# A decoder layer on eight cores: value weights on GpSimd, cross-attention copies reordered, one masked output basis, and the ffn tile by tile

### What does this kernel compute?

```python
def b_splines(x, grid):                       # 8 cubic bases per feature, grid step 0.4
    bases = ((x >= grid[:, :-1]) & (x < grid[:, 1:]))
    for k in range(1, 4): ...                 # Cox-de Boor recursion
def kan_linear(x, base_w, spline_w, spline_scaler):
    base = silu(x) @ base_w.T
    sw = spline_w * spline_scaler[..., None]
    return base + b_splines(x).reshape(n, -1) @ sw.reshape(out_f, -1).T

# x: 256 x 128 per core, 16 heads of 8
# 1. self attention, causal; v weighted three ways
new_attn = resid_gain * attn + skip_gain * eye - centre_gain * uniform
x = x + (new_attn @ v) @ cproj_w              # on layernorm(x)
# 2. cross attention on (layernorm(x), ctx, ctx)
qkv = kan_linear(concat(q, k, v))             # 384 -> 384
context = softmax(rope(q) @ rope(k).T / sqrt(8) + mask) @ v
x = x + kan_linear(context, out_base_w, out_spline_w, out_scaler)
# 3. ffn, int weights / 127
x = x + (silu(n @ wg.T) * (n @ wu.T)) @ wd.T  # n = layernorm(x)
```

### Which lines change?

Four parts. (a) attn_w and ctx_t are loaded ahead of the scalers and splines, the three value weights are multiplied by GpSimd instead of VectorE, and one warm-up has 10 matmuls instead of 12. (b) In cross attention VectorE's copy of unit u - 3 stands ahead of the maximum of unit u, ScalarE's copy one exp later; tile 0's output is turned and flipped earlier. (c) The output splines use `WholeSplines`: the whole difference is plane k, only plane k + 4 is masked, and GpSimd subtracts the lower weights from the upper ones; VectorE clips the far distance. (d) norm3 of tile 0 goes in single steps between plane work, and tile 0 runs through transpose and gate/up products ahead of tile 1; fewer `keep_clock` matmuls, in other places.

```diff
@@ Norm: dve() cut into dve_step(dve, t, n), n = 0..9, the same ten operations
+                for n in range(10):
+                    for t in tiles:
+                        self.dve_step(dve, t, n)
@@ new class
+        class WholeSplines(Splines):
+            def dve_clip_far(self, dve, t, i):
+                await_(dve, self.distance, t, i + 1)
+                nc.vector.tensor_scalar(self.far[t][:, self.at(i)], self.u[t][:, self.at(i)], 2.0, 2.0, ALU.min, ALU.subtract).then_inc(self.far_clipped.sem, 1)
...
+            def dve_cubes(self, dve, t, i):
...
+                await_(dve, self.squared, t, 2 * i + 1)
+                nc.vector.scalar_tensor_tensor(out=near2, in0=near2, scalar=4.0 / 6.0, in1=near, ...)
+                await_(dve, self.squared, t, 2 * i + 2)
+                nc.vector.scalar_tensor_tensor(out=far, in0=far2, scalar=-1.0 / 6.0, in1=far, ...)
+            def dve_whole(self, dve, t, i):
+                nc.vector.tensor_tensor(self.planes[t][:, self.at(i)], self.far[t][:, self.at(i)], cube, ALU.subtract)
+            def dve_upper(self, dve, t, i):
+                for k in range(4)[self.at(i)]:
+                    nc.vector.scalar_tensor_tensor(out=self.planes[t][:, k + 4], in0=self.source(t), scalar=H_GRID * (k - 1.5),
+                                                   in1=self.planes[t][:, k], op0=ALU.is_ge, op1=ALU.mult)
...
-        gate_bank, up_bank, down_bank = [banks[0], banks[2]], [banks[1], banks[3]], [banks[5], banks[4]]
+        gate_bank, up_bank, down_bank = [banks[0], banks[2]], [banks[1], banks[4]], [banks[5], banks[6]]
@@ sync
+                sp.dma_start(ctx_t[:], a["ctx_t"]).then_inc(ld["ctx"], 16)
+                sp.dma_start(attn_w[:], a["attn_w"]).then_inc(ld["attn"], 16)
                 load_scaler(1)
-                sp.dma_start(ctx_t[:], a["ctx_t"]).then_inc(ld["ctx"], 16)
                 load_splines(1, 0)
-                sp.dma_start(attn_w[:], a["attn_w"]).then_inc(ld["attn"], 16)
@@ gpsimd (and value_weights() is gone from vector)
+                pool.wait_ge(ld["attn"], 16)
+                for n, dst in ((0, wv[:]), (1, wv_centre[:]), (2, wv_skip[:])):
+                    last = nc.gpsimd.tensor_tensor(dst..., vw..., gains..., ALU.mult)
+                last.then_inc(small_w, 1)
...
+                nc.gpsimd.tensor_tensor(kan_wo[:, NB // 2:NB], kan_wo[:, NB // 2:NB], kan_wo[:, 0:NB // 2], ALU.subtract).then_inc(out_w_ready, 1)
@@ scalar
                 for u in range(1, 16):
                     cross.act_exp(act, u, -1.0)
-                    if (u - 1) % 2 == 0:
-                        cross.act_copy(act, u - 1)
+                    if u % 2 == 0:
+                        cross.act_copy(act, u - 2)
...
                 cross.act_flip_out(act, 0)
                 out_kan.act_fold(act, 0, 0)
+                cross.act_copy(act, 14)
                 out_kan.act_distance(act, 0, 0)
-                out_kan.act_clip(act, 0, 0)
-                out_kan.act_square(act, 0, 0)
+                out_kan.act_clip_near(act, 0, 0)
+                out_kan.act_square_near(act, 0, 0)
+                out_kan.act_square_far(act, 0, 0)
+                cross.act_values(act, 1)
                 out_kan.act_fold(act, 0, 1)
-                cross.act_values(act, 1)
...
-                for t in range(NT):
-                    norm3.act(act, t)
-                for t in range(NT):
-                    gate(t)
+                norm3.act(act, 0)
+                gate(0)
+                norm3.act(act, 1)
+                gate(1)
@@ tensor
-                warm_up(pe, 12, banks[4])
+                warm_up(pe, 10, banks[4])
...
                     cross.pe_turn(pe, u)
+                    if u == 13:
+                        cross.pe_flip(pe, 0)
...
-                    if u == 12:
+                    if u == 11:
                         cross.pe_turn_out(pe, 0)
-                    if u == 14:
-                        cross.pe_flip(pe, 0)
                 await_(pe, cross.flipped_out, 0)
+                keep_clock(pe, 4, banks[0])
                 cross.pe_turn_out(pe, 1)
                 output(0, range(0, 2))
+                keep_clock(pe, 2, banks[0])
                 cross.pe_flip(pe, 1)
-                output(0, range(2, KP))
+                output(0, range(2, 4))
+                keep_clock(pe, 4, banks[0])
+                output(0, range(4, KP))
                 keep_clock(pe, 6, banks[0])
-                for i in range(KP):
-                    output(1, range(i, i + 1))
-                    if i < KP // 2:
-                        keep_clock(pe, 1, banks[0])
-                keep_clock(pe, 12, banks[0])
-                for t in range(NT):
-                    await_(pe, x3_added, t)
-                    norm3.pe(pe, t)
+                output(1, range(0, 4))
+                keep_clock(pe, 6, banks[0])
+                output(1, range(4, KP))
+                await_(pe, x3_added, 0)
+                norm3.pe(pe, 0)
                 keep_clock(pe, 2, banks[3])
                 for n in range(2):
-                    for t in range(NT):
-                        widen(n, t)
-                for t in range(NT):
-                    down(t)
+                    widen(n, 0)
+                keep_clock(pe, 3, banks[3])
+                await_(pe, x3_added, 1)
+                norm3.pe(pe, 1)
+                for n in range(2):
+                    widen(n, 1)
+                down(0)
+                down(1)
@@ vector
                 for u in range(16):
-                    cross.dve_max(dve, u)
                     if u >= 4 and u % 2 == 0:
                         cross.dve_copy(dve, u - 3)
+                    cross.dve_max(dve, u)
...
                 residual(0, out_done, out_bank[0], x3_added)
+                norm3.dve_step(dve, 0, 0)
                 out_kan.dve_cubes(dve, 1, 1)
+                norm3.dve_step(dve, 0, 1)
+                out_kan.dve_whole(dve, 1, 1)
+                norm3.dve_step(dve, 0, 2)
+                out_kan.dve_upper(dve, 1, 1)
+                norm3.dve_step(dve, 0, 3)
                 out_kan.dve_silu(dve, 1)
+                for n in range(4, 10):
+                    norm3.dve_step(dve, 0, n)
                 residual(1, out_done, out_bank[1], x3_added)
-                norm3.dve(dve, range(NT))
+                norm3.dve(dve, [1])
```

More of the change, by code:

```diff
@@ L201, in __init__ @@
                 self.out = event(name + "_out")
-            def dve(self, dve, tiles):
[L205 to L248, removed]
@@ new lines, in dve_step @@
+            def dve_step(self, dve, t, n):
+                v = self.v[t]
+                stats, mean_var, mean, var = v[:, 0:6], v[:, 6:8], v[:, 6:7], v[:, 7:8]
+                v_eps, r0, w, cubic, r1, prod, r2 = (v[:, c:c + 1] for c in range(8, 15))
+                step = self.step[t]
+                if n:
+                    dve.wait_ge(step, n)
+                if n == 0:
+                    nc.vector.bn_stats(stats, x[:, t]).then_inc(step, 1)
+                elif n == 1:
+                    nc.vector.bn_aggr(mean_var, stats).then_inc(step, 1)
+                elif n == 2:
+                    nc.vector.tensor_scalar(v_eps, var, EPS, None, ALU.add).then_inc(step, 1)
+                elif n == 3:
+                    nc.vector.tensor_scalar(r0.bitcast(I32), v_eps.bitcast(I32), -0.5, RSQRT_MAGIC, ALU.mult, ALU.add).then_inc(step, 1)
+                elif n == 4:
+                    nc.vector.tensor_scalar(w, r0, v_eps, r0, ALU.mult, ALU.mult).then_inc(step, 1)
+                elif n == 5:
+                    nc.vector.tensor_scalar(cubic, w, 10.0 / 3.0, w, ALU.subtract, ALU.mult).then_inc(step, 1)
+                elif n == 6:
+                    nc.vector.tensor_scalar(r1, cubic, 5.0, r0, ALU.add, ALU.mult).then_inc(step, 1)
+                elif n == 7:
+                    nc.vector.tensor_scalar(prod, r1, v_eps, r1, ALU.mult, ALU.mult).then_inc(step, 1)
+                elif n == 8:
+                    nc.vector.tensor_scalar(r2, prod, 3.0 / CUBIC**2, r1, ALU.subtract, ALU.mult).then_inc(step, 1)
+                elif n == 9:
+                    nc.vector.tensor_scalar(self.xn[t][:], x[:, t], mean, r2, ALU.subtract, ALU.mult).then_inc(self.normed.sem, 1)
@@ L568, in pe_wait, with __init__, act_clip_near, act_square_near @@
                     await_(pe, self.silu, t)
+        class WholeSplines(Splines):
+            def __init__(self, *args, **kw):
+                super().__init__(*args, **kw)
+                self.masked = event(args[0] + "_upper", NB // 2)
+                self.far_clipped = event(args[0] + "_far_clipped", self.groups)
+                self.near_clipped = event(args[0] + "_near_clipped", self.groups)
+            def dve_clip_far(self, dve, t, i):
+                await_(dve, self.distance, t, i + 1)
+                nc.vector.tensor_scalar(self.far[t][:, self.at(i)], self.u[t][:, self.at(i)], 2.0, 2.0, ALU.min, ALU.subtract).then_inc(self.far_clipped.sem, 1)
```

(109 more changed lines are left out.)

### What did one profiled run look like?

The page is one execution under the profiler, slowest core; times in us unless marked ns, Lnnn a source line. Parts: engine busy times, 40 slices in busy tenths (PEclk is TensorE's granted clock), DMA queues, the critical chain, the costliest instruction groups (busy, mean ns, idle before and its releaser), DMA issues.

```text
span 121.6 us, 2529 instructions; the slowest of 8 cores (117.3 to 121.6 us)
## 1 busy us (share of the span) xinstructions
PE 103.5 (85%) x881; PEld 79.3 (65%) x882; DVE 78.1 (64%) x258; ACT 69.6 (57%) x173; POOL 40.9 (34%) x54
## 2 busy tenths in 40 slices
PE   6999299999999698899799977789698829989792
PEld 2356173877888498799799754466566528766491
DVE  1903993787678549895914664666669468687531
ACT  4019567429496989478000158656758898990130
POOL 7201999999999999400000000000000000000000
PEclk9999756999999999999999999999999975599999
DMA  3999999999500000000000000000000000000001
GB/s 99 140 241 312 330 337 311 320 315 332 210 14 0 0 0 5 0 0 0 5 0 0 0 0 0 0 5 3 0 5 0 0 3 5 0 0 0 0 0 43
DMA packets 3180, 9.23 MB, mean 76 GB/s; under 512 B 352, under 2 KB 1632, under 8 KB 3168
## 3 DMA queue, kind: packets, MB, share of 16 engines
q1 hardware_dynamic: 3168, 9.08, 25.1%
HBM read 8.94 MB, written 0.13 MB: 75 GB/s over the span
## 4 chain that ended last, share of the span: by engine, by line
PE 50%; DVE 21%; ACT 14%; DMA 7%; issue 4%; SPq 2%; DVEq 0%
PE bank L346 9%; PE bank L464 7%; DMA attn_w<-in_attn_w 7%; PE bank L885 6%; PE bank L890 4%; PE bank L432 3%; PE bank L375 3%; PE bank L183 3%; ACT ctx_kan_u L510 3%; DVE probs L360 2%; ACT ctx_kan_u L516 2%; DVE bank L475 2%; PE bank L387 2%; ACT ctx_kan_far L523 2%; PE bank L923 2%
## 5 line engine op out<-in xcount | busy, mean ns | idle before, releaser
L686 POOL TENSOR_TENSOR spl<-spl,scaler 128x384 f32<-128x384 f32 x24 | 23.5, 1009 | 5.8 <-DMA spl<-in_spline 5.7
L346 PE MATMUL bank<-consts,exps 128*128 128x128 f32 x112 | 17.4, 280 | 4.3 <-DVE probs L360 3.3
L475 DVE CUSTOM_DVE_ANT_0 bank<-bank,mask_q 128x256 f32<-128x256 f32 x32 | 12.9, 450 | 9.2 <-PE bank L464 9.2
L346 PEld LDWEIGHTS bank<-consts,exps 128*128 128x128 f32 x112 | 12.3, 140 | 9.1 <-issue 5.5
L335 ACT ACTIVATE exps<-bank,cross_row_max 128x256 f32<-128x256 f32 x32 | 13.1, 480 | 3.6 <-DVE cross_row_max L475 3.6
L360 DVE COPY probs<-bank 128x512 f32<-128x512 f32 x15 | 10.3, 688 | 5.7 <-PE bank L346 5.2
L335 ACT ACTIVATE exps<-bank,self_row_max 128x128 f32<-128x128 f32 (+1 forms) x32 | 11.0, 434 | 3.8 <-DVE self_row_max L442 3.8
L356 ACT ACTIVATE probs<-bank 128x512 f32<-128x512 f32 x13 | 7.8, 599 | 8.1 <-PE bank L346 7.9
L183 PE MATMUL bank<-idle_in 128*128 128x512 bf16 x27 | 10.5, 564 | 1.4 <-DVE idle_in L1093 1.2
L464 PE MATMUL bank<-cross_k,cross_qz 32*128 32x256 f32 x64 | 9.1, 400 | 0.0
L885 PE MATMUL bank<-ctx_kan_planes,spl 128*128 128x128 f32 x64 | 8.6, 278 | 0.4 <-issue 0.4
(11 more groups left out here) (132 smaller groups left out, 194.0 us busy)
## 6 DMA issues: line engine op xcount, KB each, us to landing
spl<-in_spline SPq DMA_DIRECT2D x6, 768.0 KB, 12.0
out_w<-in_out_w SPq DMA_DIRECT2D x1, 640.0 KB, 20.1
scaler<-in_scaler SPq DMA_DIRECT2D x3, 192.0 KB, 8.2
base<-in_base SPq DMA_DIRECT2D x1, 576.0 KB, 13.6
rope_c<-in_rope SPq DMA_DIRECT2D x1, 576.0 KB, 19.2
ffn_i<-in_ffn SPq DMA_DIRECT2D x1, 576.0 KB, 20.9
uniform<-in_uniform SPq DMA_DIRECT2D x1, 256.0 KB, 8.8
mask_q<-in_mask_q SPq DMA_DIRECT2D x1, 256.0 KB, 19.2
```

What stands on the lines that cost most here:

```text
L346: last = nc.tensor.transpose(banks[self.turn_bank[u]][:, b * P:(b + 1) * P], exps[u % len(exps)][:, b * P:(b + 1) * P], ident)
L475: last = nc.vector.tensor_tensor_reduce(o[:, g, :], o[:, g, :], mask_q[:, t], -1.0, LARGE, ALU.add, ALU.min, self.row_max[t][:, h:h + 1])
L686: nc.gpsimd.tensor_tensor(dst, kan_w(r, c), scaler[:, r], ALU.mult).then_inc(done, 1)
```

### What were the times without the change?

| what | before |
|---|---|
| median of 3 runs | 122.91 us |
| profiled execution, its own time | 123.38 us |
| its span (slowest core), spans of all | 121.6 us (117.3 to 121.6) |
| busy: PE, DVE, ACT, POOL | 103.5, 78.1, 69.6, 40.9 us |
| chain that ended last, by engine | PE 50%, DVE 21%, ACT 14%, DMA 7%, issue 4% |
| costliest lines of that chain | L346 9%, L464 7%, attn_w transfer 7%, L885 6%, L890 4% |
| DMA | 9.23 MB, all loads landed by about 35 us |

### What did the forecast say?

The prediction took a chain passing from engine to engine (TensorE 50%, VectorE 21%, ScalarE 14%, attn_w transfer 7%) as the bound. 122.9 - 3.7 - 2.0 - 1.7 = 115.5 us, 112.0 to 119.0 in 8 of 10.

### What happened to the run time?

Change in run time: -5.7%.

| | before | changed | ratio, 95% interval |
|---|---|---|---|
| median | 123.03 us (4 runs, 122.49 to 123.65) | 116.09 us (4 runs, 115.63 to 116.53) | 0.9428 [0.9355, 0.9502] |
| profiled execution, its own time | 123.38 us | 115.89 us | |
| its span, spans of all cores | 121.6 (117.3 to 121.6) | 114.1 (110.6 to 114.1) | |
| busy PE, DVE, ACT, POOL | 103.5, 78.1, 69.6, 40.9 | 100.8, 78.0, 67.4, 43.2 | |

What follows compares the result with a forecast made beforehand.

Steps and rivals of the forecast that it cites:

- Start: Kernel start: attn_w issued fifth, value weights on GpSimd, warm-up two matmuls shorter; first turn at 17 to 18.5 us; 3.7 us gained.
- GpSimd's weights come up to 1 us later and stay ahead of their readers: At the start: GpSimd, given the value weights too, delays its other weights by up to 1 us, without holding up their readers.
- Cross attention: Copy of the probabilities ahead of the row maximum runs beside the scores; 0.3 in each of seven pairs, 2.0 us gained.
- Tail: Output splines, norm and ffn at the end: 2.4 us gained, less 0.7 for new ordering waits, so 1.7 us.
- the ffn's end: Tail: with tile 0 ahead, half of the 2.03 and of the 1.62 leaves the path, 1.8 us gained.
- 1.4 booked (1.8 - 0.4): Tail: 1.8 us gained with tile 0 ahead, less about 0.4 for two norms in turn instead of interleaved.
- the splines: Tail: far clips of 0.51 leave ScalarE, but a tanh and a square move onto the chain; about 1.0 us gained.
- new ordering waits: Tail: waits brought by the new order, taking 0.7 us back from the 2.4 booked.
- The way to the other side: Clock halves at start of attention and in ffn, ScalarE's later copies lengthen pairs: 124.5 us; slower by over 1%, chance 0.04.

### Why was the prediction right in its sum and wrong in its parts?

The main cause of the outcome is the new order in cross attention. With that order alone put back, the changed kernel took 120.62 us instead of 116.09, so it is worth 4.5 of the 6.9 us, 4.0 of them up to the last exp of cross attention; the tail is worth 2.2 (118.29 without it), the start 0.25 (116.34 without it).

- *Start, booked 3.7 us.* This step failed. What it said of the start itself holds: attn_w is off the chain, TensorE reaches the first turn at 15.80 instead of 21.65 us, earlier than the 17 to 18.5 that were forecast, because the idle time was gone and the granted clock stayed at 1.00 from 12 to 30 us, where it had been 0.62 from 12 to 21: the warm-up took 2.16 us for 3.93, and only two matmuls of 0.35 had been booked. What failed is "GpSimd's weights come up to 1 us later and stay ahead of their readers". They came no later (the eight products of the q weights begin at 37.12 us for 37.29), and their readers are not what mattered: GpSimd also holds VectorE. Everything ahead of norm2 moved 5 us earlier, GpSimd's run of weights did not, and tile 0's last step of norm2 now falls onto another part of that run, three sums that GpSimd works off back to back (two of the splines, one of the base weights). There it is held until GpSimd pauses: 1.6 to 2.9 us on the eight cores, for 0.35 when nothing holds it. Before, it came behind that pause on seven of the eight cores, where GpSimd multiplies back to back as well, and there it got through behind the operation under way, in 0.5 to 1.0 us. TensorE idles behind it, on five of eight cores the clock falls to 1.2 GHz there (four transposes in 1.11 us instead of 0.66), and tile 1's step, made late by that, is held for 2 us too. Of 5.85 us, 0.68 were left at the first cross scores.
- That this is the cause was shown by making GpSimd wait once for each of the two steps: the kernel fell to 111.65 us, 4.4 less, and then the new start was worth 3.8 us (115.47 with the old one). In the traces the first cross scores come 1.6 us later in the changed kernel than with GpSimd waiting on the three cores whose clock did not fall, and 4.4 us later on the five where it did. So about 1.6 us are the first wait, and the rest is the fall of the clock and the second wait behind it (an estimate from one profiled execution of each kernel). The Trainium skill bears on it: "SBUF — State Buffer", section "Who interferes with whom", has VectorE and GpSimd share one port pair as an exclusive lock, which `tensor_scalar` can take in its two-port mode, the loser blocked for the whole instruction. The trace of the kernel before agrees: there the step waited out the operation that was under way, 1.04 us at most. But in the changed kernel with only idle matmuls added to TensorE's gaps, the wait went on over three ends of GpSimd operations and 3.51 us, until a pause; the measurement decides.
- *Cross attention, booked 2.0 us.* The mechanism was right, the copy had stood behind the maximum, and the size was off: 4.5. A pair of units takes 2.61 us on average for 3.28, so 0.67 less and not 0.3. Only 0.3 was booked because ScalarE's later copy was to take part back. It took 0.3 us in all, a new wait of TensorE for that copy. TensorE's wait for VectorE's copy, 1.01 us each time and 3.3 us in all, went to zero, and VectorE's wait for the scores fell from 7.6 to 1.5 us, as the scores now come sooner. TensorE is idle for 1.1 us ahead of its turns from 72 us on, for 4.3 before.
- *Tail, booked 1.7 us.* 2.2 measured. The far clip takes 0.29 on VectorE for 0.51 on ScalarE; the ffn's end took as forecast, with half of the widening and of the down products off the path. From the last residual ahead of norm3 to the last of all the kernel took 8.71 us (110.62 to 119.33) and takes 7.19 (104.64 to 111.83), 1.5 less, against 1.4 booked (1.8 - 0.4). From the last exp of cross attention to that residual it takes 14.7 us for 16.0; 0.5 of these 1.3 belong to the new order in cross attention, so the splines give about 0.8 for 1.0 booked. That leaves nothing of the 0.7 that were booked for new ordering waits. A small part is the clock: it fell in this stage on all eight cores before and falls on none now, although clock-keeping matmuls were taken out. With the old tail put back, the cores whose clock fell there took 0.2 to 0.4 us longer than the two others.
- *The way to the other side.* Its 124.5 us were not added up from rows. It was that the clock would halve at the start of attention and in the ffn, for want of clock-keeping matmuls. It did halve, but in neither place: between 37 and 43 and between 48 and 54 us, behind the held norm steps. Only part of the start's gain was lost by it.
- *Total.* 115.5 us forecast, 116.09 measured. 3.45 us too much at the start and 3.0 too little in the other two nearly cancel; the near hit is luck and says nothing for the parts.

### What carries over to other kernels?

When a stage is brought forward, look at which engine does not move with it: here GpSimd's run of weight products and sums, from 11 to 51 us, stayed where it was, and a VectorE step that had been let through behind one operation was now held over two or three. Two waits that let GpSimd pause for that step were worth 4.4 us in a kernel whose change was worth 6.9. Where two engines serve one chain in turn, put the operation whose input is ready ahead of the one whose input is being made; a copy of 0.56 us in the wrong place cost TensorE 1.01 us each time.

### What did the runs show of the hardware?

- A VectorE `tensor_scalar` of 128x128 fp32, SBUF to SBUF, beside back-to-back GpSimd operations can be held over several of them, until GpSimd's stream has a pause, even one of 0.1 us: 2.08, 2.03 and 3.51 us for 0.35. It is not always held so long: in the kernel before, on seven of eight cores, it came upon products that follow each other as closely and got through behind the one under way (0.47 to 1.04 us). What decides between the two is not shown. The same norm's 128x1 steps beside the same GpSimd run take 0.15 to 0.28 us, wherever they fall, and so do the products whose input is in PSUM (0.22 each).
- The value weights, three 128x128 products, took 0.85, 1.00 and 1.01 us on VectorE while GpSimd was busy, and 0.41, 0.40 and 0.41 on GpSimd.
- Eight cores with one program differ by up to 3.5 us in one execution (110.6 to 114.1) according to whether TensorE's clock fell: the three at a mean of 1.000 took 110.6 to 110.9, the five others 113.2 to 114.1. The slowest core sets the time, so a fall of the clock that takes only some cores is paid in full.
- From the first cross scores to the end, with GpSimd idle and the clock at 1.00 in the changed kernel, eight cores agree within 0.1 us (47.20 to 47.25; 54.01 to 54.11 before). The spread between the cores arises ahead of it, where GpSimd runs and the clock falls on some.
